# A reordered start of an attention and feed-forward kernel: clock warm-up, later and earlier loads, V's bias moved, one write on another queue

## The diff under test

TensorE transposes the identity 14 times before it waits for the first weights. GpSimd issues the load of batch 0's x rows after its fills and after the rows of the rotation and of the biases have come, not as its first instruction. V's bias for the first batch moves from around k's scale and split to behind them, on TensorE's list as well. SyncE writes q's parts and loads q's stacks of pairs 0 and 1 while VectorE works on k; ScalarE issues the two writes of k's parts. The order of SyncE's load of the second batch's transposed x changes with it. The rotations count on a semaphore of their own.

```diff
-START_OPS = (7, 8, 15, 16)
-START_UNITS = [*proj_units(0, 0), *proj_units(0, 1), ("scale", 0, 0), *v_units(0)[:2], ("scale", 0, 1), *v_units(0)[2:]]
+START_UNITS = [*proj_units(0, 0), *proj_units(0, 1), ("scale", 0, 0), ("scale", 0, 1), *v_units(0)]
+WARM_UP = 14
...
         @block.sync
+            for i, half in enumerate((parts[:], parts_b)):
+                sp.wait_ge(start_split, i + 1)
+                sp.dma_start(q_scratch.ap()[0, :, i].rearrange("t p n -> p t n"), half).then_inc(start_written[i], 16)
+            for i in range(2):
+                sp.wait_ge(start_written[i], 16)
+            load_q_stack(0)
             units.wait_full(sp, ("V", 0, 3))
             sp.dma_start(xT_sb[:], xT[1]).then_inc(xT_loaded, 16)
-            for i in range(4):
-                sp.wait_ge(start_split, START_OPS[i])
-                sp.dma_start((q_scratch, k_scratch)[i // 2].ap()[0, :, i % 2].rearrange("t p n -> p t n"),
-                             (parts[:], parts_b)[i % 2]).then_inc(start_written[i % 2], 16)
+            load_q_stack(1)
             for i in range(2):
                 sp.wait_ge(start_written[i], 2 * 16)
             sp.wait_ge(pool_setup, 6)
-            load_stacks(0)
-            load_stacks(1)
+            load_k_stack(0)
+            load_k_stack(1)
             load_edges(0)
             load_max(0)
-            load_stacks(2)
-            load_stacks(3)
+            for n in range(2, RING):
+                load_q_stack(n)
+                load_k_stack(n)
...
         @block.tensor
+            pe.wait_ge(pool_setup, 4)
+            for _ in range(WARM_UP):
+                nc.tensor.transpose(o_bank[:, 0:P], ident[:], ident[:])
             pe.wait_ge(w_q_loaded, 16)
             for unit in START_UNITS:
...
         @block.scalar
+            for i, half in enumerate((parts[:], parts_b)):
+                act.wait_ge(start_split, 3 + i)
+                act.dma_start(k_scratch.ap()[0, :, i].rearrange("t p n -> p t n"), half).then_inc(start_written[i], 16)
...
         @block.vector
             rotate(nc.vector.tensor_tensor, work_of(0, 1), rotated)
-            v_out(("V", 0, 0))
-            v_out(("V", 0, 1))
             make_scale(("scale", 0, 1))
             low_start(1, work_of(0, 1))
-            v_out(("V", 0, 2))
-            v_out(("V", 0, 3))
+            for unit in v_units(0):
+                v_out(unit)
...
         @block.gpsimd
-            load_x(0)
             nc.gpsimd.memset(v_pair[:], 0.0).then_inc(pool_setup, 1)
...
             pool.wait_ge(rows_loaded, 7 * 16)
+            load_x(0)
             pool.wait_ge(max_split, 1)
```

More of the change, by code:

```diff
@@ L391, in build @@
         start_split = sem("start_split")
+        start_rotated = sem("start_rotated")
         start_written = [sem(f"start_written_{i}") for i in range(2)]
@@ L457, in _, with load_q_stack @@
         def _(sp):
-            def load_stacks(n):
+            def load_q_stack(n):
                 b, j, r = n // PAIRS, n % PAIRS, n % RING
@@ L465, in load_stacks, with load_k_stack @@
                     sp.dma_start(q_stack[row + lo_end:row + STACK, r], q_rows[b, hi, cols]).then_inc(stack_loaded[r], 16)
+            def load_k_stack(n):
+                b, j, r = n // PAIRS, n % PAIRS, n % RING
+                for h in range(2):
+                    cols = slice((2 * j + h) * N, (2 * j + h + 1) * N)
+                    hi, lo_end, row = slice(0, D), 2 * D, h * ROWS
                     sp.dma_start(k_stack[row:row + D, r], k_rows[b, hi, cols]).then_inc(stack_loaded[r], 16)
@@ L489, in load_freed_stack @@
                     wait(sp, scratch_written, (n + RING) // PAIRS * 64)
-                    load_stacks(n + RING)
+                    load_q_stack(n + RING)
+                    load_k_stack(n + RING)
             def store_out(m):
@@ L794, in elu_inputs @@
                     if c == 1:
-                        act.wait_ge(start_split, START_OPS[-1])
+                        act.wait_ge(start_split, 4)
                     elif c > 1:
@@ L855, in _ @@
                 for c, (src, dst) in enumerate(((w[:, 3], parts[:]), (w[:, 1], parts_b))):
-                    act.wait_ge(start_split, 8 * which + 3 + 3 * c)
+                    act.wait_ge(start_rotated, 6 * which + 3 + 3 * c)
                     if which == 1:
@@ L1068, in rotated @@
                 ops[0] += 1
-                ins.then_inc(start_split, 1)
+                ins.then_inc(start_rotated, 1)
                 if ops[0] in (2, 4):
@@ L1073, in rotated @@
                     join_sums(0, 1)
-                dve.wait_ge(start_split, ops[0])
+                dve.wait_ge(start_rotated, ops[0])
             rotate(nc.vector.tensor_tensor, work[:], rotated)
@@ L1079, in _ @@
             dve.wait_ge(elu_done, 4)
-            ops[0] = 8
             rotate(nc.vector.tensor_tensor, work_of(0, 1), rotated)
-            v_out(("V", 0, 0))
-            v_out(("V", 0, 1))
             make_scale(("scale", 0, 1))
             low_start(1, work_of(0, 1))
-            v_out(("V", 0, 2))
-            v_out(("V", 0, 3))
+            for unit in v_units(0):
+                v_out(unit)
             dve.wait_ge(k_loaded, 6 * 16)
```

## The computation

```python
# x: 8 batches x 1024 rows x 256 channels, 16 heads of 16
qkv = x @ w_qkv.T + b_qkv                   # q, k, v
q, k = rope(elu(q) + 1), rope(elu(k) + 1)   # rotation of even and odd channels
attn = softmax(q @ k.T / 4) @ v             # per head
lepe = conv1d(v, w_lepe, taps=3) + b_lepe   # per channel, along the rows
x = layernorm(x + attn + lepe)
h = concat([x, -x])                         # 512
h = 2 * relu(s0 * (h @ sign(k0)))           # 1024
h = 2 * relu(s1 * (h @ sign(k1)))           # 1024
x = layernorm(x + s2 * (h @ sign(k2)))      # 256
```

## Baseline

| | |
|---|---|
| median of 3 runs | 2185.26 us (2184.11 to 2188.7) |
| the profiled execution | 2188.8 us, its span 2187.0 us |
| TensorE busy | 2104.7 us (96%) |
| VectorE busy | 1673.0 us (76%) |
| ScalarE busy | 1491.6 us (68%) |
| GpSimd busy | 916.1 us (42%) |
| granted TensorE clock, first five of 40 slices | 0.8, 0.5, 0.9 or more, 0.9 or more, 0.9 or more |
| the chain that ended last | TensorE 83%, VectorE 10%, ScalarE 4%, DMA 1% |

### Profiler output for the unedited kernel

The page is one execution under the profiler, slowest core; times in us unless marked ns, Lnnn a source line. Parts: engine busy times, 40 slices in busy tenths (PEclk is TensorE's granted clock), DMA queues, the critical chain, the costliest instruction groups (busy, mean ns, idle before and its releaser), DMA issues.

```text
span 2187.0 us, 43073 instructions
## 1 busy us (share of the span) xinstructions
PE 2104.7 (96%) x16896; PEld 850.9 (39%) x16896; DVE 1673.0 (76%) x3027; ACT 1491.6 (68%) x2867; POOL 916.1 (42%) x530
## 2 busy tenths in 40 slices
PE   4999999999999999999999999999999999999988
PEld 2133333344433434334343443434343343434345
DVE  7888888787787887778787877878778788877233
ACT  3298788766767667776777767776677766767532
POOL 2548159430856037470484407661275704300000
PEclk8599999999999999999999999999999999999999
DMA  5101110011010200111000110002101110000001
GB/s 179 31 14 41 54 37 26 25 49 38 16 35 18 87 17 9 35 55 54 14 25 25 66 40 16 28 16 75 31 15 35 31 56 16 16 9 28 2 0 39
DMA packets 40428, 76.85 MB, mean 35 GB/s; under 512 B 15025, under 2 KB 19489, under 8 KB 37281
## 3 DMA queue, kind: packets, MB, share of 16 engines
q1 hardware_dynamic: 35040, 51.02, 8.5%
q0 software_dynamic: 5184, 23.07, 2.8%
HBM read 46.27 MB, written 25.17 MB: 33 GB/s over the span
## 4 chain that ended last, share of the span: by engine, by line
PE 83%; DVE 10%; ACT 4%; issue 1%; DMA 1%; SPq 0%; POOL 0%; POOLq 0%; DVEq 0%; ACTq 0%
PE unit_banks L674 25%; PE unit_banks L559 22%; PE o_bank L604 20%; DVE maxima L931 6%; PE unit_banks L687 5%; PE unit_banks L631 5%; ACT probs L763 3%; PE unit_banks L642 2%; PE unit_banks L569 2%; PE unit_banks L619 1%; DVE hT L1000 1%; DVE h0T L1003 1%; PE unit_banks L612 0%; ACT h0T L822 0%; DMA xT_sb<-in_xT 0%
## 5 line engine op out<-in xcount | busy, mean ns | idle before, releaser
L931 DVE TENSOR_REDUCE maxima<-unit_banks 128x1 f32<-128x512 f32 x2048 | 1308.2, 684 | 367.9 <-PE unit_banks L559 364.1
L763 ACT ACTIVATE probs<-unit_banks 128x512 f32<-128x512 f32 x2048 | 1115.9, 597 | 565.6 <-PE unit_banks L569 559.9
L559 PE MATMUL unit_banks<-k_stack,q_stack 48*128 48x512 f16 x2048 | 655.1, 391 | 44.1 <-DMA k_stack<-k_scratch 23.4
L569 PE MATMUL unit_banks<-q_stack,k_stack 50*128 50x512 f16 x2048 | 648.9, 386 | 4.7 <-ACT probs L763 3.5
L604 PE MATMUL o_bank<-probs,v_pair 128*32 128x256 f32 x8192 | 565.5, 388 | 0.6
L674 PE MATMUL unit_banks<-h0T,w 128*128 128x512 f16 x2048 | 480.2, 380 | 0.0
L1258 POOL TENSOR_TENSOR attn<-o_rows_sb,rden 128x256 f32<-128x256 f32 x63 | 39.2, 622 | 875.8 <-DVE rden L944 864.7
L559 PEld LDWEIGHTS unit_banks<-k_stack,q_stack 48*128 48x128 f16 x2048 | 154.8, 94 | 562.8 <-DVE maxima L931 277.1
L604 PEld LDWEIGHTS o_bank<-probs,v_pair 128*32 128x32 f32 x8192 | 207.4, 109 | 297.6 <-issue 217.9
L674 PEld LDWEIGHTS unit_banks<-h0T,w 128*128 128x128 f16 x2048 | 188.9, 98 | 223.9 <-issue 34.2
L569 PEld LDWEIGHTS unit_banks<-q_stack,k_stack 50*128 50x128 f16 x2048 | 155.2, 93 | 36.2 <-ACT probs L763 27.7
(11 more groups left out here) (126 smaller groups left out, 1556.7 us busy)
## 6 DMA issues: line engine op xcount, KB each, us to landing
rows<-in_x POOLq DMA_DIRECT2D x8, 1024.0 KB, 5.2
xT_sb<-in_xT SPq DMA_DIRECT2D x8, 1024.0 KB, 14.2
q_stack<-q_scratch SPq DMA_DIRECT2D x128, 64.0 KB, 2.1
k_stack<-k_scratch SPq DMA_DIRECT2D x128, 64.0 KB, 2.0
q_scratch<-parts POOLq DMA_DIRECT2D x14, 512.0 KB, 3.3
k_scratch<-parts POOLq DMA_DIRECT2D x14, 512.0 KB, 3.3
out<-rows SPq DMA_DIRECT2D x7, 1024.0 KB, 4.0
q_stack<-q_scratch SPq DMA_DIRECT2D x128, 32.0 KB, 1.9
```

What stands on the lines that cost most here:

```text
L559: nc.tensor.matmul(units.out(unit), q_stack[row:row + STACK, r, t * P:(t + 1) * P], k_stack[row:row + STACK, r, half * 512:(half + 1) * 51 ...
L569: nc.tensor.matmul(units.out(unit), k_stack[row:end, r, kt * P:(kt + 1) * P], q_stack[row:end, r, half * 512:(half + 1) * 512], start=True ...
L763: nc.scalar.activation(probs[:, 2 * (kt % 2) + h, half * 512:(half + 1) * 512], units.out(unit), ACT.Exp, scale=exp_regs[2 * (n % PAIRS) + ...
L931: nc.vector.reduce_max(maxima[:, v // T % 2, h * T + t, half:half + 1], units.out(unit), AXIS_X)\
```

## Measured

Run time stayed within half a per cent, down by 0.34%.

The changed kernel takes 2178.55 us (median of 7 runs, 2177.97 to 2183.36) against 2187.71 us (7 runs, 2184.11 to 2190.94, the three given further up among them). The ratio is 0.9966 with a 95% interval of 0.9956 to 0.9975: 7.4 us less (5.5 to 9.6), worked out on 2187.71 us. The medians lie 9.2 us apart, the means 7.5 us.

The account below looks back on a forecast made before the run. Behind the start TensorE was taken as the bound, busy 96% of the span. Four terms at the start, together 6.5 us, less 0.2 us for VectorE's slack, gave 6.3 us off: 2179.0 us, 8 in 10 between 2175.0 and 2182.5 us.

Parts of the forecast that it names:

- That the start stands on the chain and its microseconds come off the end: Chain up to the first row maximum, at 57.69 us: microseconds taken off it should come off the end.
- x transposed 1.8 us earlier once the x rows don't load beside it: Load of x transposed: no longer sharing the engines with the 1 MB load of x, it lands 1.8 us earlier.
- 1.7 us from a TensorE at full clock at the first projection: First projection loads: 0.43 us apart instead of 0.86 us, so four intervals save about 1.7 us.
- The transpositions end near the landing and cost nothing: Ahead of the first projection: the added transpositions end about when x transposed lands, at no cost.
- 1.2 us from V's bias behind k's scale: VectorE ahead of k's scale: V's bias leaves the chain, saving 1.2 us of its 1.29.
- 1.8 us from the q loads done early: SyncE's stack loads ahead of the first maximum: only k loads remain, saving four issues of 0.46 us, 1.8 us.
- Nothing from writing k on ScalarE's queue: k's write ahead of the stack loads: issuing it from ScalarE's queue gives nothing by itself.
- VectorE's slack is used up, costing 0.2 us: VectorE before the first maximum: the third and fourth term use up its 3.04 us of slack; 0.2 us taken off.
- The risk that the clock rises later and eats the gain: Dense score and value products: some 18 us longer at half speed, losing 9 us against 6.3 gained: 2188 us.

## Looking back

### Why the prediction was right, and which of its terms were off

The main cause of the gain is that VectorE's first row maximum, which starts the pipelined part, comes 7.46 us earlier (57.69 to 50.23 us), and the same work follows. The time fell by 7.4 us (5.5 to 9.6). Undoing parts moves both. With V's bias and the q loads put back, the first maximum is 4.8 us earlier than in the kernel before, and the time 6.1 us lower (3.3 to 8.7). With the transpositions taken out and the x rows loaded first, it is 2.1 us earlier, and the time 2.4 us lower (0.2 to 4.4). That the two early parts (the transpositions and the later load of the x rows) count in the time is clear of the noise: without them the ratio is 0.9989 (0.9980 to 0.9999), with them 0.9966 (0.9956 to 0.9975). For the two later ones (V's bias and the q loads) it is not: without them it is 0.9972 (0.9960 to 0.9985). Their worth is read from the traces.

The forecast was 2179.0 us, and 2178.55 us were measured. That they are so near is luck in part. The forecast took 6.3 us off the 2185.26 us of three runs. With all seven runs that starting point is 2187.71 us, and the gain is 7.4 us; the two misses go opposite ways. The mechanism was right, and its terms were off as follows.

- **That the start stands on the chain and its microseconds come off the end:** right within the intervals, which are 2 us wide to either side, by the figures above.
- **x transposed 1.8 us earlier once the x rows don't load beside it:** right in kind, too small. The first projection moved from 9.76 to 7.04 us, 2.72 us. With only the x rows put back first, it came at 9.96 us and the first maximum 2.87 us later. The load ahead cost all of its transfer: between 4 and 12 us the DMA engines of the kernel before moved 385 to 425 GB/s, which makes 1 MB 2.5 to 2.7 us (an estimate).
- **1.7 us from a TensorE at full clock at the first projection:** right, a little small. The step from there to the second ELU shrank by 2.13 us. Behind the fourth product it is now ScalarE that sets the pace, with a table load of 1.28 us and its work for ELU without a wait, so TensorE's speed counts in full only up to there. The low clock is read from the loads, which took 0.34 us and not 0.19; the granted clock in the profile shows 1.00 over them. Without the transpositions alone, the second ELU came 1.54 us later and the first maximum 1.16 us. How many loads are slow varies from run to run: three intervals in that run, more in the run with both early parts undone, whose load at 14.94 us, 5.3 us behind its first projection, is still slow. With the 14 transpositions in place and more of them added later on, two loads were still slow, and the second ELU came at 16.49 us instead of 15.51.
- **The transpositions end near the landing and cost nothing:** near it, yes; nothing, not quite. In the changed kernel x transposed landed at 6.5 us and the transpositions ended at 7.04 us, so they held the projections for some 0.4 us (an estimate). That the run without them started at 7.09 us is due to its own landing, at 6.96 us.
- **1.2 us from V's bias behind k's scale:** right, 1.19 us in the trace (44.99 us less 20.36 before, 38.95 less 15.51 after); no run undid it alone.
- **1.8 us from the q loads done early:** four issues were saved, but k's write let the first stack load begin 3.37 us after its issue (42.71 to 46.08 us) instead of 3.03, so 1.55 us came through.
- **Nothing from writing k on ScalarE's queue:** nothing speaks against it, but no run undid it alone. From it the stack loads began 3.02 to 3.43 us after k's second write, in seven traces; from SyncE's queue 3.03 us, in one. The Trainium skill says the same (DMA: Bandwidth & Descriptors, section "Issuing engines are not separate DMA queues"): DMAs of all issuing engines end on the same 16 DMA engines, and only issue time is saved. The traces agree in that the write became no faster.
- **VectorE's slack is used up, costing 0.2 us:** its wait ahead of the first maximum shrank from 3.04 to 0.42 us and cost nothing. It is all but gone: without the transpositions the write landed sooner, and the first maximum then waited for VectorE's own weight work, not for data.
- **The risk that the clock rises later and eats the gain:** it went the other way in the two profiled executions. The granted clock rose 41.6 us behind the first maximum before and 35.5 us after, and 2.4 us of the 10.3 us between their spans came there (the distance grew from 7.46 to 9.83 us by the second batch's first projection). The runs scatter by as much. 19 runs of the kernel before reached from 2183.6 to 2191.1 us: the four with a mean granted clock of 0.985 took 2183.6 to 2185.3 us, the seven at 0.980 to 0.981 took 2190.3 to 2191.1 us. At 0.985 the changed kernel took 2178.0 and 2178.6 us, about 6.5 us less. But with V's bias and the q loads put back it took 2178.5 to 2179.9 us at 0.985, so such a match is no finer than some 2 us. Nor is the rise behind the maxima all that scatters. From the first maximum to the end, seven profiled executions with the same work there took 2124.5 to 2130.1 us. The longest, with both early parts undone, was at 0.50 once more from 1842 to 1855.7 us. Whether the change makes an early rise likelier stays open; 7.4 us measured (up to 9.6) against 7.46 us of start leave at most some 2 us for it.

### What to carry to other kernels

In a kernel whose steady part is bound by one engine, read the chain of waits from the first instruction to the start of that part: a microsecond there is worth about one at the end (7.46 us of start gave 7.4 us, 5.5 to 9.6), and each step can be priced from rows. At the very start order loads by when their data are read, as a transfer of 1 MB not needed yet cost 2.9 us of the one that was. Compare one profile with another only up to the point where their clocks part; here that was worth 2.4 us, a third of the effect, and behind that point single executions with the same work differed by up to 5.6 us.

### What the runs showed of the hardware

Transpositions of f32 alone can bring TensorE to full clock, and they hold it there. After 14 of them and 1.72 us of waiting, with the x rows loaded first, the projection loads were 0.43 us apart from the second on; without transpositions they were 0.86 us apart, three times or more. In two other executions one or two loads behind the same 14 still took 0.34 us, so 14 are not always enough. At the start the load times are the only sign of this, as the profile's granted clock shows 1.00 there in every run. And 120 of them, put in behind V's projections, kept the granted clock at 1.00 from 34.0 to 47.3 us, at 0.11 us each, where the same stretch without them is at 0.50 from 38.0 us on. The Trainium skill (TensorE: Matmul & The Clock Gate, "Part 4: PE-mode transpose") says that transpose mode does not count as busy in the same way and that the full clock does not engage for it; for these f32 transpositions the measurement decides otherwise.

A stretch counted as busy can still be at the low clock. In the stage of the maxima each score product waits for VectorE to free its bank, TensorE is shown busy for 31.1 of 32.7 us, and the clock is 0.50 throughout. That was so even with the 120 transpositions ahead of it, when it was 1.00 right before. The same page (section "A second HAM failure mode: psum-queue depth-cycling") tells of short idle spells between groups of matmuls, with which the clock swings between its two levels. The trace agrees in part: the low clock is there, but it does not swing. One more transposition behind each product did not bring the clock back; each pair took 0.94 us instead of the product's 0.60 us.

The clock also fell at a wait that the new order made. In the changed kernel TensorE stood idle for 2.86 us ahead of k's head bounds, and the granted clock was low in the stretch behind it, shown here for that kernel (the length, then busy us and count of TensorE, its weight loads, VectorE, ScalarE and GpSimd, then the granted clock, the DMA share and GB/s):

```profile
24.30:27.80 3.50, 3.50 (x11) 2.96 (x12) 2.63 (x5) 0.69 (x1) 0.00 (x0) 0.51 0.00 1
```

V's products ran slower there (32 in 8.58 us, where 16 took 3.70 us in the kernel before), which cost nothing, as V's bias comes only at 42.60 us.
